# One image's residual fetched a stage earlier, into the buffer of its own result

## What was changed

The residual of image 1 no longer goes through stage 2's ring. It comes as an input of its own, already skewed, and is loaded in 20 pieces during groups 10 to 29 of stage 1 straight into the second skewed buffer, which is now allocated before stage 1. In stage 2 the chunk's sum is written over it. To make room, the Toeplitz matrices have 3 slots in place of 4, and stage 1's side buffers (corner, LSTM weights, bias) lie in the last 5800 columns of the skewed buffer; the last 7 pieces of the load wait until those are no longer used.

```diff
 SLOTS = 4
+TOEP_SLOTS = 3
+SKEWED_GROUPS = range(10, 30)
+SIDE_GROUPS = 7
+SIDE = 5800
+IN_PLACE = 1
...
-        toep = [sb(f"toep{s}", [P, GC, 2, P]) for s in range(SLOTS)]
+        toep = [sb(f"toep{s}", [P, GC, 2, P]) for s in range(TOEP_SLOTS)]
...
-        corner = sb("corner", [P, CORNER, CORNER * B])
-        w = sb("gate_w", [P, 2 * NG * P])
-        w_abs = sb("gate_w_abs", [P, 2 * NG * P])
+        corner = beside(CORNER * CORNER * B).rearrange("p (i j) -> p i j", i=CORNER)
+        w = beside(2 * NG * P)
+        w_abs = beside(2 * NG * P)
...
             for g in range(G):
+                if g + TOEP_SLOTS < G:
+                    sp.wait_ge(conv_done, GC * (g + 1))
+                    load_toeplitz(g + TOEP_SLOTS)
                 if g + SLOTS < G:
-                    sp.wait_ge(conv_done, GC * (g + 1))
                     load(g + SLOTS)
                 if g >= 1:
                     store(g - 1)
+                if g in SKEWED_GROUPS:
+                    q = SKEWED_GROUPS.index(g)
+                    first = len(SKEWED_GROUPS) - SIDE_GROUPS
+                    if q < first:
+                        c0, c1 = ((S_LEN - SIDE) * p // first for p in (q, q + 1))
+                    else:
+                        c0, c1 = (S_LEN - SIDE + SIDE * (p - first) // SIDE_GROUPS for p in (q, q + 1))
+                    if q == first:
+                        sp.wait_ge(side_done, 1)
+                    sp.dma_start(x2_last[:, c0:c1], skewed_x[:, c0:c1]).then_inc(skewed_loaded, 16)
             store(G - 1)
+            sp.wait_ge(skewed_loaded, 16 * len(SKEWED_GROUPS))
...
@@ end of split_bias, run by VectorE in group W_MAX_GROUP + 6 = 25 @@
-                chain(op)
+                op.then_inc(side_done, 1)
...
@@ stage 2, loads @@
                 sp.dma_start(h_in[s][:], conv[:, chunk * CHUNK:(chunk + 1) * CHUNK, b, :]).then_inc(h_loaded[s], 16)
+                if b == IN_PLACE:
+                    continue
                 sp.dma_start(x_in[s][:], x_res[b, :, chunk * CHUNK * TILES:(chunk + 1) * CHUNK * TILES]
...
@@ stage 2, TensorE @@
-                pe.wait_ge(x_loaded[s], 16 * (n // RING + 1))
-                pe.matmul(ps[bank + 1][:], keep["eye"][:], x_in[s][:, 2 * TILES:4 * TILES], start=False, stop=True
-                          ).then_inc(y_and_x, 1)
+                if b == IN_PLACE:
+                    residual = target(b, chunk, 1).rearrange("p u j t -> p u (j t)")
+                else:
+                    pe.wait_ge(x_loaded[s], 16 * x_loads(n))
+                    residual = x_in[s][:, 2 * TILES:4 * TILES]
+                pe.matmul(ps[bank + 1][:], keep["eye"][:], residual, start=False, stop=True).then_inc(y_and_x, 1)
...
@@ stage 2, VectorE @@
-                dve.wait_ge(x_loaded[s], 16 * (n // RING + 1))
+                place = target(b, chunk, 0).rearrange("p u j t -> p u (j t)")
+                if b == IN_PLACE:
+                    residual = place
+                else:
+                    dve.wait_ge(x_loaded[s], 16 * x_loads(n))
+                    residual = x_in[s][:, 0:2 * TILES].rearrange("p (u m) -> p u m", u=NT)
```

More of the change, by code:

```diff
@@ L66 @@
 W_MAX_GROUP = 19
+SKEWED_GROUPS = range(10, 30)
+SIDE_GROUPS = 7
+SIDE = 5800
+IN_PLACE = 1
+S_LEN = (T - 1) * 2 * HW + T - 1 + HW * HW
 def hold(engine, sem, value, held):
@@ L90, in kept_buffers, with stage1 @@
     }
-def stage1(nc, keep, x_tiles, toeplitz, corner_x, corner_kernels, identity, lstm_w, lstm_b, lstm_b_row, conv_out, stats_out):
+def stage1(nc, keep, skewed_x, x2_last, x_tiles, toeplitz, corner_x, corner_kernels, identity, lstm_w, lstm_b, lstm_b_row, conv_out, stats_out):
     with ExitStack() as ctx:
@@ L117, in stage1, with beside @@
         shift_scale = [sb(f"shift_scale{s}", [P, 2, B]) for s in range(SLOTS)]
-        corner = sb("corner", [P, CORNER, CORNER * B])
-        w = sb("gate_w", [P, 2 * NG * P])
-        w_abs = sb("gate_w_abs", [P, 2 * NG * P])
+        side = [S_LEN - SIDE]
+        def beside(cols):
+            side[0] += cols
+            return x2_last[:, side[0] - cols:side[0]]
+        corner = beside(CORNER * CORNER * B).rearrange("p (i j) -> p i j", i=CORNER)
+        w = beside(2 * NG * P)
+        w_abs = beside(2 * NG * P)
         w_max = sb("w_max", [P, 4])
@@ L124, in stage1 @@
         w_scale = sb("w_scale", [P, 1])
-        bias_row = sb("gate_bias_row", [P, NSIG * P])
-        bias_rest = sb("gate_bias_rest", [P, 2, NSIG * P])
-        bias_bf = ctx.enter_context(nc.sbuf_tensor("gate_bias_bf", [P, 3, NSIG * P], BF16))
+        bias_row = beside(NSIG * P)
+        bias_rest = beside(2 * NSIG * P).rearrange("p (q m) -> p q m", q=2)
+        bias_bf = beside(3 * NSIG * P // 2).bitcast(BF16).rearrange("p (q m) -> p q m", q=3)
         conv_ps = [ctx.enter_context(nc.psum_tensor(f"conv_ps{r}", [P, B * TILES], F32)) for r in range(CONV_RING)]
@@ L134, in stage1 @@
         x_loaded = [sem(f"x_loaded{s}") for s in range(SLOTS)]
-        toep_loaded = [sem(f"toep_loaded{s}") for s in range(SLOTS)]
+        toep_loaded = [sem(f"toep_loaded{s}") for s in range(TOEP_SLOTS)]
         conv_stored = [sem(f"conv_stored{s}") for s in range(2)]
@@ L162, in stage1 @@
         w_max_read = sem("w_max_read")
+        skewed_loaded = sem("skewed_loaded")
+        side_done = sem("side_done")
         block = ctx.enter_context(nc.Block())
@@ L170, in load, with load_toeplitz @@
                 sp.dma_start(x_in[s][:].rearrange("p c b t -> p (c b t)"), x_tiles[g]).then_inc(x_loaded[s], 16)
+            def load_toeplitz(g):
+                s = g % TOEP_SLOTS
                 sp.dma_start(toep[s][:].rearrange("k c r m -> k (c r m)"), toeplitz[g]).then_inc(toep_loaded[s], 16)
@@ L183, in _ @@
                 load(g)
+                load_toeplitz(g)
             sp.dma_start(corner[:], corner_x).then_inc(corner_loaded, 16)
@@ L187, in _ @@
                 load(g)
+            load_toeplitz(2)
             sp.dma_start(w[:], lstm_w).then_inc(w_loaded, 16)
@@ L239, in channel @@
                         mm = pe.matmul(conv_ps[m % CONV_RING][:, bb * TILES:(bb + 2) * TILES],
-                                       toep[g % SLOTS][:, c, right, :], rhs, start=(right == 0), stop=(right == 1))
+                                       toep[g % TOEP_SLOTS][:, c, right, :], rhs, start=(right == 0), stop=(right == 1))
                 mm.then_inc(conv_done, 1)
@@ L253, in _ @@
                 pe.wait_ge(normed, g + 1)
-                pe.wait_ge(toep_loaded[g % SLOTS], 16 * (g // SLOTS + 1))
+                pe.wait_ge(toep_loaded[g % TOEP_SLOTS], 16 * (g // TOEP_SLOTS + 1))
                 channel(g, 0)
@@ L464 @@
 UNITS = CHUNKS * CHUNK // 2
-S_LEN = (T - 1) * 2 * HW + T - 1 + HW * HW
 def corner_phases(chunk):
@@ L549, in by_row, with x_loads @@
             return pair.rearrange("p j (u t) -> p u j t", t=NT)
+        def x_loads(n):
+            b, chunk = divmod(n, CHUNKS)
+            return n // RING + 1 - (CHUNKS // RING if b > IN_PLACE else 0)
         def patches_before(chunk):
@@ L726, in _ @@
                     dve.wait_ge(stored[b % IMAGES], 16 * 4 * (b // IMAGES))
-                dve.wait_ge(x_loaded[s], 16 * (n // RING + 1))
+                place = target(b, chunk, 0).rearrange("p u j t -> p u (j t)")
[4 more added lines that the diff above has]
+                    residual = x_in[s][:, 0:2 * TILES].rearrange("p (u m) -> p u m", u=NT)
                 dve.wait_ge(y_done, n + 1)
                 dve.scalar_tensor_tensor(
[L730 to L733, removed]
+                    out=place, in0=ps[2 * n % BANKS][:].rearrange("p (u m) -> p u m", u=NT), scalar=bias[:, 0:1],
+                    in1=residual, op0=ALU.add, op1=ALU.add).then_inc(by_vector, 1)
                 if chunk:
@@ L1169, in _, with build @@
                         kept_parts(k + 1)
-def build(nc, out, x_tiles, toeplitz, x_res, corner_x, corner_kernels, w_out, b_out, group_mean, identity, lstm_w, lstm_b, lstm_b_row):
+def build(nc, out, x_tiles, toeplitz, x_res, skewed_x, corner_x, corner_kernels, w_out, b_out, group_mean, identity, lstm_w, lstm_b, lstm_b_row):
     conv = nc.dram_tensor("conv_scratch", (G * 2, P, B * TILES), F32, kind="Internal").ap()
@@ L1178, in build @@
         kept = kept_buffers(nc, ctx)
-        stage1(nc, kept, x_tiles, toeplitz, corner_x, corner_kernels, identity, lstm_w, lstm_b, lstm_b_row, conv, stats)
         x2_last = ctx.enter_context(nc.sbuf_tensor("skewed_last", [P, S_LEN], F32))
+        stage1(nc, kept, skewed_x, x2_last, x_tiles, toeplitz, corner_x, corner_kernels, identity, lstm_w, lstm_b, lstm_b_row, conv, stats)
         stage2(nc, kept, ln, conv.rearrange("q (h ph) (b t) -> (q h) ph b t", h=2, b=B), stats, x_res,
@@ L1232, in skewed_residual, with skewed_image @@
     return np.ascontiguousarray(pairs.transpose(0, 1, 2, 4, 3, 5).reshape(B, C, PH * TILES))
+def skewed_image(x):
+    th, tw = skew_index()
+    tiles = x.reshape(NT, T, NT, T, C)[th[:NT, :NT], :, tw[:NT, :NT]]
```

(7 more changed lines are left out.)

## The computation

```python
# layer 0: group norm, 7x7 circular convolutions, a scan, a projection
xn = _gn(x)                                  # 32 groups of 4 channels
gate_A = sigmoid(circular_conv(xn, gate_A_kernel))
gate_B = sigmoid(circular_conv(xn, gate_B_kernel))
a_t = A_kernel_at_the_corner * gate_A        # nonzero in 7x7 pixels only
b_t = circular_conv(xn, B_kernel) * gate_B
h = heinsen_scan(a_t, b_t, T=8)
x = x + h @ W_out + b_out                    # the residual of this case
# layer 1: group norm and a two-dimensional LSTM
f0, f1, i, o = sigmoid(...); c = f0*c_up + f1*c_left + i*tanh(...); h = o*tanh(c)
x = x + h_all
```

## Where the time went without the edit

| quantity | value |
|---|---|
| time, median of 3 (lowest, highest) | 2066.18 us (2064.02, 2067.3) |
| profiled execution, its own time | 2064.94 us |
| its span in the profile | 2063.2 us |
| busy over the span: PE, DVE, ACT, POOL | 88%, 84%, 60%, 14% |
| granted clock of TensorE, mean | 0.947 |
| moved by DMA | 333.74 MB, mean 162 GB/s |

### Its profile

The page is one execution under the profiler, slowest core; times in us unless marked ns, Lnnn a source line. Parts: engine busy times, 40 slices in busy tenths (PEclk is TensorE's granted clock), DMA queues, the critical chain, the costliest instruction groups (busy, mean ns, idle before and its releaser), DMA issues.

```text
span 2063.2 us, 50332 instructions
## 1 busy us (share of the span) xinstructions
PE 1821.5 (88%) x20445; PEld 1374.2 (67%) x20445; DVE 1723.0 (84%) x5063; ACT 1238.2 (60%) x2441; POOL 295.1 (14%) x386
## 2 busy tenths in 40 slices
PE   6999999996766864799999999999999998999874
PEld 2444444442322324789998889988899888999873
DVE  4899988985766975788889999999999999888874
ACT  2776767666322324677766666666666666667662
POOL 3343434332111111000000000000000000000000
PEclk9999999998888985899999999999999999999985
DMA  7667676652999989665633333333322333335445
GB/s 307 268 268 270 266 275 261 264 216 82 321 387 397 382 307 230 114 117 94 116 73 76 78 81 83 82 80 77 75 61 59 69 76 73 61 69 96 76 79 106
DMA packets 214617, 333.74 MB, mean 162 GB/s; under 512 B 133744, under 2 KB 170992, under 8 KB 208240
## 3 DMA queue, kind: packets, MB, share of 16 engines
q1 hardware_dynamic: 195760, 238.51, 34.8%
q0 software_dynamic: 16896, 66.85, 17.8%
q10 hardware_dynamic: 1728, 25.17, 2.9%
HBM read 187.69 MB, written 133.96 MB: 156 GB/s over the span
## 4 chain that ended last, share of the span: by engine, by line
DVE 40%; PE 10%; ACT 7%; issue 3%; SPq 1%; POOL 1%; DMA 0%; DVEq 0%; ACTq 0%
PE gates_ps L978 9%; DVE kept L1086 7%; ACT tanh_c L1063 6%; DVE cell L1104 6%; DVE h_split L1135 6%; DVE h_rows L1123 5%; DVE kept_sum L1091 4%; DVE new L1097 4%; DVE h_split L1126 3%; DVE hsum L1145 3%; DVE h_split L1114 2%; SPq L923 1%; PE gates_ps L985 1%; ACT gates L1052 1%; POOL h_rows L945 0%
## 5 line engine op out<-in xcount | busy, mean ns | idle before, releaser
L978 PE MATMUL gates_ps<-x_split,gate_w_split 128*128 128x26 f16 (+48 forms) x7350 | 525.5, 222 | 8.6 <-issue 4.8
L978 PE MATMUL gates_ps<-h_split,gate_w_split 128*128 128x28 f16 (+46 forms) x7422 | 446.3, 210 | 57.8 <-DVE h_split L1126 25.5
L978 PEld LDWEIGHTS gates_ps<-x_split,gate_w_split 128*128 128x128 f16 x7350 | 458.6, 98 | 12.5 <-issue 3.8
L239 PE MATMUL conv_ps<-x_in,toep 128*128 128x512 f32 x1024 | 458.1, 601 | 9.3 <-POOL x_in L218 8.9
L978 PEld LDWEIGHTS gates_ps<-h_split,gate_w_split 128*128 128x128 f16 x7422 | 374.8, 98 | 80.9 <-DVE h_split L1114 30.8
L1063 ACT ACTIVATE tanh_c<-cell 128x36 f32<-128x36 f32 (+31 forms) x490 | 155.0, 316 | 391.6 <-DVE cell L1104 390.2
L1052 ACT ACTIVATE gates<-gates_ps,ps_scale 128x144 f32<-128x144 f32 (+31 forms) x490 | 339.9, 694 | 53.0 <-PE gates_ps L978 47.8
L239 PEld LDWEIGHTS conv_ps<-x_in,toep 128*128 128x128 f32 x1024 | 189.6, 190 | 231.2 <-issue 218.5
L978 PE MATMUL gates_ps<-hsum,gate_w_split 128*128 128x154 f16 (+60 forms) x2169 | 219.4, 245 | 28.4 <-DVE hsum L1145 23.1
L1086 DVE TENSOR_TENSOR kept<-gates,cell 128x72 f32<-128x72 f32 (+31 forms) x490 | 211.5, 432 | 33.5 <-ACT gates L1052 31.0
L275 ACT ACTIVATE gate<-conv_ps 64x1024 f32<-64x1024 f32 x128 | 130.4, 1019 | 167.1 <-PE conv_ps L239 166.0
(11 more groups left out here) (112 smaller groups left out, 1953.8 us busy)
## 6 DMA issues: line engine op xcount, KB each, us to landing
x_in<-x_tiles SPq DMA_DIRECT2D x32, 2312.0 KB, 8.7
out<-h_rows POOLq DMA_DIRECT2D x31, 2048.0 KB, 14.0
conv_scratch<-soft SPq DMA_DIRECT2D x32, 1024.0 KB, 5.1
h_in<-conv_scratch SPq DMA_DIRECT2D x64, 512.0 KB, 5.4
xr_in<-x_res SPq DMA_DIRECT2D x64, 512.0 KB, 6.4
toep<-toeplitz SPq DMA_DIRECT2D x32, 512.0 KB, 9.7
out<-skewed ACTq DMA_DIRECT2D x8, 2048.0 KB, 17.3
out<-skewed_last ACTq DMA_DIRECT2D x4, 2048.0 KB, 17.3
```

The source lines that it names most:

```text
L239: mm = pe.matmul(conv_ps[m % CONV_RING][:, bb * TILES:(bb + 2) * TILES], toep[g % SLOTS][:, c, right, :], rhs, start=(right == 0), stop=(r ...
L978: return pe.matmul(gate_ps[g], w_split[:, w_half, part, GATES.index(g), :], rhs, start=start, stop=stop, skip_group_check=True)
```

## Measured

Run time went up by 0.97%.

The changed kernel takes 2086.6 us (median of 4, 2084.64 to 2087.29) against 2065.47 us for the kernel before in the same runs. The ratio is 1.0097, with a 95% interval of 1.0085 to 1.0108: it is slower by 21 us. The profiled execution took 2084.64 us, with a span of 2082.9 us.

A forecast was written before the change was run, and what follows sets the result against it. Transfers were taken to bound image 1 in stage 2, with VectorE as floor. The sum was 2066.2 - 10.5 (stage 2 gain) + 5 (stage 1 loss) = 2060.7 us; it predicted 2060.5 us, range 2052 to 2069 us.

The forecast's parts named there:

- The DMA share of image 1 is 1.03, so its bytes bound it, and VectorE's work is the floor: Stage 2, image 1: 8.4 MB less is worth 21.6 us by transfers, but VectorE's floor allows at most 12.5 us.
- the 50 that the prediction took as left: Stage 2, image 1: 46.35 us of VectorE work and some 4 us at the change of images, about 50 us.
- The read with a step may cost VectorE 400 ns an add: Stage 2, image 1's in-place add: 1130 ns grows by up to 400 ns, 6 us at worst over 16 chunks, counted 2.
- The wait in the queue stalls VectorE for about 9 us, and TensorE with it: Stage 1, group 23: queue waits for group 25's bias split, delaying the statistics store behind a 2312 KB load; about 9 us.
- Some 4 us of the stall are made up later and 5 us stay: Stage 1 after the stall: TensorE idles 3.7 of 60 us, VectorE 9.2, so some 4 us are recovered, 5 lost.
- The added 9.3 MB fit into the DMA's idle time of stage 1: Stage 1: the added 9.3 MB of loads fit into the DMA's idle time.
- The strongest way to the other side, 2075 us,: Stage 1's 9 us stall wholly kept, a second of 6 us, strided reads leaving 6 us of gain: 2075 us.
- second stall: Stage 1, the group after the first stall: a further stall of 6 us, part of the 2075 us case.

## Review

### Why the prediction was wrong

It forecast 2060.5 us (2052 to 2069), a gain of 10.5 us in stage 2 against a loss of 5 us in stage 1. Measured were 2086.6 us against 2065.5 before. The main causes are two. The wait that the change puts into the queue of stage 1 costs 11.7 us: with the wait moved behind the work it waits for, and the same data loaded, the kernel took 2074.94 us. The identity matmul that reads image 1's residual with a step of eight elements costs about 9.5 us: with that matmul reading packed data besides (half of image 1's residual is left out), it took 2064.02 us, 10.9 us less, of which 1.4 us lay ahead of the first matmul that differs. And there was next to no gain to set against them: the kernel before without image 1's residual load took 2063.59 us, which is not told apart from the 2065.39 us with it.

- **The DMA share of image 1 is 1.03, so its bytes bound it, and VectorE's work is the floor (a gain of up to 12.5 us, counted as 10.5): this step failed.** The share of 1.03 is a mean over two different stretches. First the store of image 0 takes 8.09 of 9.16 MB moved in 22 us while the loads starve and the engines wait (15.7 us on VectorE). Then chunks come every 2.92 us, with VectorE busy for 32.76 us of the 33.2 from 605.8 us on, so a lighter DMA cannot speed them up. Taking the load away from the kernel before shortened image 1 by 1.4 us, and stage 2 by 2.9 us in the traces. Only when the store was issued in four parts, with the load away and the matmul packed, did image 1 fall to 50.36 us, near the 50 that the prediction took as left. The Trainium skill, "DMA: Bandwidth & Descriptors", "Queues, rings and completion order", says that each DMA engine takes turns between its queues packet by packet. By this rule the queue with the larger packets gets the larger share of bytes, and the trace agrees: 542 packets of 14.9 KB against 693 of 1.5 KB.
- **The read with a step may cost VectorE 400 ns an add, counted as 2 us for the image: near for VectorE, but TensorE's read with the same step was put at nothing, and this step failed.** VectorE's in-place add took 1133 ns against 1123 with a packed residual, and its next instruction started about 0.08 us later behind it; the image got 1.35 us longer by it. TensorE's matmuls already kept it busy for almost all of a chunk (33.06 of 33.2 us in the kernel before). Its instruction went from 606 to 1088 ns, and the chunk, 3.02 us with that matmul packed, took 3.55 us. The Trainium skill, "SBUF — State Buffer", section "Door 1: The DMA port swizzle", says that an access that crosses into another line of 16 bytes pays. The residual's step is 32 bytes, so every element does, and for TensorE the trace agrees; VectorE's add writes with that step in both kernels, and reading with it as well added only the 0.08 us.
- **The wait in the queue stalls VectorE for about 9 us, and TensorE with it: right in its mechanism.** The queue stood still from 383 to 411 us, and the wait for the statistics store was 10.2 us on VectorE. Ahead of that store stood not only the 2312 KB load but also a Toeplitz load and a piece of the residual. TensorE waited 10.3 us longer than before.
- **Some 4 us of the stall are made up later and 5 us stay: failed.** Stage 2 began 12.8 us later. The 3.7 us in which TensorE idled between 400 and 460 us were taken as slack, but 2.23 us of them are the very wait that the stop lengthened; behind it TensorE waited 1.5 us up to the end of stage 1 in the kernel before, and still 1.1 us in the changed one. And the standstill had a price of its own: TensorE's granted clock went down to 1.2 GHz in it, and its next 24 matmuls took 13.53 us in place of 10.56. That only a long stop has this price is not shown: in the kernel before without image 1's residual load, whose stage 1 is unchanged, the clock fell behind the 2.23 us wait too, and the same 24 matmuls took 13.62 us.
- **The added 9.3 MB fit into the DMA's idle time of stage 1: right.** With the wait moved, stage 2 began at 515.44 us against 515.68 before.
- **The strongest way to the other side, 2075 us,** had both the right causes, the stall and TensorE's read, but let 6 us of a gain remain of which next to nothing existed. No second stall came; the rest of the loss in stage 1 was the fallen clock.

### What to carry to other kernels

A stretch with the DMA at its limit need not gain from fewer bytes: split it at its longest wait and ask, part by part, which queue moves the bytes and which engine sets the pace behind it. Before a wait is put into a queue that issues everything in order, find when it ends and what stands behind it; here it stood two groups ahead of the work it waits for, and with it moved stage 2 began no later than before the change. An operand that moves to a new layout has to be priced on every engine that reads it, the busiest first.

### What the runs showed of the hardware that had not been expected

- A 128 x 512 fp32 matmul instruction with its moving operand in steps of eight elements took 1088 ns, a packed one 606 ns; VectorE's add of the same shape went from 1123 to 1133 ns when one operand changed from packed to that step, and its next instruction started 1.04 us behind it in place of 0.97.
- A store in packets of 14.9 KB beside loads in packets of 1.5 KB took 8.09 of 9.16 MB in 22 us.
- In a stop of TensorE of 12.55 us (410.9 to 423.4 us) its granted clock was 1.00 in the stretch to 415 us and 0.50 in that from 419 us; it was 0.64 in the stretch from 427 us and 1.00 in that from 431 us. A stop of 2.23 us at the same place went both ways: in the profiled kernel before the clock stayed at 1.00, and in the profiled kernel without image 1's residual load it fell to 0.50.
